# Four layers of attention, MLP and experts on eight cores: fewer keep-warm matmuls, epsilon inside the aggregate, 32-row score matmuls

## The chip, the cores and the metric

One Trainium2 chip, eight cores. Each core works on 2 of the 16 sequences, 128 tokens of 128 features, with all weights; the cores don't talk to each other. Everything is float32 but for the causal mask and the keep-warm operands, which are bfloat16. The metric is the device time of the slowest core in microseconds.

## What is computed

Four blocks one after the other, all with 16 heads of 8 features and layer norms over 128 features:

```
h = (x - mean) / sqrt(var + 1e-5) * g + b
L0: x += attn(ln1(x), causal, rope);  x += attn(ln2(x) against ctx, rope);  x += gelu(ln3(x) W1 + b1) W2 + b2
L1: x += attn(lnq(x) against lnkv(ctx));  x += silu(x W1 + b1) W2 + b2
L2: the 10 tokens of a sequence with the highest score are replaced by attn(x against ctx)
L3: x += attn(ln(x));  x += attn(ln(x) against ln(ctx));  x += sum over the 2 best of 8 experts of gate * expert(ln(x))
attn = softmax(q k^T / sqrt(8)) v, then the output projection
```

## The kernel before

The program has nine layers, in the order sa0, ca0, ff0, ca1, ff1, ca2, sa3, ca3, moe (sa is self attention, ca attention against the context, ff an MLP). Each depends on the one before, and there is one tile of 128 tokens, so nothing can be pipelined across layers. Each engine has its own instruction list, written out by hand in the order of the layers, with semaphores between them; an engine never takes a later instruction ahead of one that waits. SyncE issues the weight loads in the order of the layers; none is touched by the change.

An attention layer runs so:

1. `norm`, VectorE (L484 to L495): bn_stats over the tokens' features into `stats` (6 numbers), bn_aggr into `moments` (mean, variance), an add of epsilon into `var_eps` (L486). GpSimd raises it to -1/2 (`inverse_root`, L326). VectorE meanwhile copies x out of PSUM (L488), and TensorE begins the next sum, `residual` (L678 bias, L680 x, L682 bias of the values). Then VectorE makes `xhat` (L491), TensorE turns it (`turn`, L692), and VectorE scales it by g and b into `feat_self` (L495).
2. `project` (L713) makes the queries and, in self attention, the keys; in the layers with rope twice, for the turned partner. `place_queries` (L529) multiplies them with a half mask: the tile `queries` has, for each sequence, the queries twice along its free size, once with the features of the second half zeroed and once with those of the first. With rope, three VectorE operations (`rope`, L501 to L506) come ahead of it. The keys are spread in the same way over four slots, by ScalarE (L375), VectorE (L519) or GpSimd (L334).
3. Scores (L801): for each of 2 sequences and 2 strips of 64 features, one matmul of 64 rows, 128 columns (2 halves x 64 queries) and 256 moving columns (4 slots x 64 keys) into a PSUM bank of its own. The profile counts two instructions for each float32 matmul. In sa0 a matmul with the causal mask (L786) is ahead of it, after ScalarE's copy of the context (L415).
4. `shift`, VectorE (L540 maximum, L546 subtraction); ScalarE does the subtraction for bank 1 (L395). TensorE turns each bank (L823), ScalarE takes the exponential (L403), TensorE multiplies it with ones and with the values (L837, tiles of 32 columns), VectorE inverts the denominators (L552) and scales the heads (L556), TensorE projects them (L848).

TensorE would wait in many of these places. There `keep_warm` (L666) issues matmuls of zeros, 32 columns by 256 moving columns in bfloat16, whose result nobody reads. How many stand at each place is in the table `WARM`: `turn` ahead of the turn's wait, `h` ahead of the wait for `feat_self`, `q` ahead of the wait for the queries, `shift00` to `shift11` ahead of the transposes of each bank, `o0` ahead of the wait for the heads. There are 148 in all.

```
for _ in range(WARM[layer].get(wait, 0)):
    mm(bank[0:BLOCK_F, 0:WARM_N], zeros16[:, :].broadcast_to([P, BLOCK_F]), zeros16[:, :].broadcast_to([P, WARM_N]), start=True, stop=True)
```

In ca2 the queue of TensorE also holds the second product of ff1, half of it ahead of the scores and half behind them. In moe the eight experts follow each other with no wait to speak of.

Of the kernel before, what the change touches and what calls it, by code (L numbers as in the profile page):

```python
# [15 lines left out]
ALU = mybir.AluOpType  # L16
# [15 lines left out]
BLOCK = EVENS * SEQ  # L32
BLOCK_F = D // BLOCKS
HALF_F = EVENS * HD
FF = 512
CH = FF // P
EXPERTS = 8
# [58 lines left out]
for _n, _w in (("half", HALVES), ("slot", SLOTS), ("causal", SEQ), ("cos", SEQ), ("sin", SEQ), ("ones", 3 * HALF_F),  # L96
# [7 lines left out]


WARM = {
    "sa0": dict(turn=18, h=3, q=7, o0=6),
    "ca0": dict(turn=5, h=3, q=8, shift00=1, shift01=2, shift10=1, o0=6),
    "ff0": dict(turn=3, h=2),
    "ca1": dict(turn=3, h=3, q=3, shift01=1, shift10=1, o0=6),  # L110
    "ff1": dict(h=2),
    "ca2": dict(turn=3, shift01=1, shift10=1, o0=2),
    "sa3": dict(turn=8, h=3, shift00=1, shift01=2, shift10=1, o0=6),
    "ca3": dict(turn=3, h=3, q=3, shift00=1, shift01=2, shift10=1, o0=6),
    "moe": dict(turn=14, h=3),
}


def build(nc, x_in, ctx_in, weights, mlp_w, moe_w1, moe_w2, router_w, cols, rows, identity, tables, out):
    with ExitStack() as ctx:  # L120
        def sb(name, shape, dt=F32):
            return ctx.enter_context(nc.sbuf_tensor(name, shape, dt))
# [23 lines left out]
        ctx_sb = sb("ctx_sb", [P, D])  # L146
        xhat = sb("xhat", [P, D])
        ctx_hat = sb("ctx_hat", [P, D])
        stats, moments, var_eps, rstd = sb("stats", [P, 6]), sb("moments", [P, 2]), sb("var_eps", [P, 1]), sb("rstd", [P, 1])
        cstats, cmoments, cvar_eps, crstd = sb("cstats", [P, 6]), sb("cmoments", [P, 2]), sb("cvar_eps", [P, 1]), sb("crstd", [P, 1])  # L150

        feat = {k: sb(f"feat_{k}", [P, P]) for k in ("self", "ctx", "ctx1", "ctx3")}
        rope_q, rope_k = (sb(f"rope_{k}", [P, 3, SEQS_CORE, SEQ]) for k in "qk")
        queries = sb("queries", [P, SEQS_CORE, HALVES, SEQ])
        keys = sb("keys", [P, len(ATTNS), SEQS_CORE, SLOTS, SEQ])

        values = sb("values", [P, len(ATTNS), SEQS_CORE * BLOCKS, 3, HALF_F])
# [150 lines left out]
        @block.gpsimd  # L308
        def _(pool):
            chain = [0]  # L310

            def link(ins):

                chain[0] += 1
                ins.then_inc(pool_chain, 1)
                pool.wait_ge(pool_chain, chain[0])

            pool.memset(zeros16[:, :], 0.0).then_inc(warm_zeros_made, 1)  # L318
            link(pool.memset(minus_half[:, :], -0.5))
            pool.memset(gates[:, :], 0.0).then_inc(gates_cleared, 1)  # L320
            pool.memset(values[:, :, :, :, :].rearrange("p b g t f -> p (b g t f)"), 0.0).then_inc(zeros_made, 1)

            def inverse_root(l):

                pool.wait_ge(variance_ready, l + 1)
                pool.tensor_tensor(rstd[:, :], var_eps[:, :], minus_half[:, :], ALU.pow).then_inc(rstd_ready, 1)  # L326

            def spread_keys(name):

                a = ATTNS.index(name)  # L330
                pool.wait_ge(keys_roped, a + 1)
                pool.wait_ge(tables_loaded, 16)
                roped = rope_k[:, 2].rearrange("p s q -> p (s q)")
                pool.tensor_tensor(keys[:, a], spread(roped, SLOTS), mask("slot", SLOTS), ALU.mult).then_inc(keys_spread, 1)  # L334

            inverse_root(0)
            spread_keys("sa0")

            pool.wait_ge(cols_loaded, 16)
            pool.tensor_copy(score_wide[:, :], col("ca2", "score").broadcast_to([P, SEQ])).then_inc(columns_made, 1)  # L340
            spread_keys("ca0")
            inverse_root(NORMS.index("ca0"))
            pool.wait_ge(ctx_variance, 1)
            pool.tensor_tensor(crstd[:, :], cvar_eps[:, :], minus_half[:, :], ALU.pow).then_inc(ctx_rstd, 1)
            inverse_root(NORMS.index("ff0"))
            inverse_root(NORMS.index("ca1"))

            pool.wait_ge(tokens_chosen, 1)
            wait_x(pool, LAYER["ca2"])
            pool.tensor_tensor(x_kept[:, :], x_sb[:, :], chosen[:, 1:2].broadcast_to([P, D]), ALU.mult).then_inc(kept_ready, 1)  # L350
            for name in ("sa3", "ca3", "moe"):
                inverse_root(NORMS.index(name))
# [111 lines left out]
        def _(dve):  # L464
# [3 lines left out]
            def link(ins):  # L468

                chain[0] += 1  # L470
                ins.then_inc(dve_chain, 1)
                dve.wait_ge(dve_chain, chain[0])

            def norm(n):

                name = LAYERS[n]["name"]
                l = NORMS.index(name)
                if n == 0 or n - 1 == LAYER["ca2"]:
                    wait_x(dve, n)
                    src = x_sb[:, :]  # L480
                else:
                    dve.wait_ge(y_ready, n)
                    src = ps_y[:, 0:D]
                link(v.bn_stats(stats[:, :], src))  # L484
                link(v.bn_aggr(moments[:, :], stats[:, :]))
                v.tensor_scalar(var_eps[:, :], moments[:, 1:2], LN_EPS, None, ALU.add).then_inc(variance_ready, 1)  # L486
                if n > 0 and LAYERS[n - 1]["name"] in SAVED:
                    v.tensor_copy(x_sb[:, :], ps_y[:, 0:D]).then_inc(x_saved, 1)  # L488
                dve.wait_ge(rstd_ready, l + 1)
                wait_x(dve, n)  # L490
                v.tensor_scalar(xhat[:, :], x_sb[:, :], moments[:, 0:1], rstd[:, :], ALU.subtract, ALU.mult).then_inc(xhat_ready, 1)  # L491

                dve.wait_ge(h_turned, n + 1)
                dve.wait_ge(cols_loaded, 16)
                v.tensor_scalar(feat["self"][:, :], ps_turn, col(name, "g"), col(name, "b"), ALU.mult, ALU.add).then_inc(h_ready, 1)  # L495

            def rope(name, which, ps, parts):


                if (name, which) in COLUMN_BIAS:  # L500
                    v.scalar_tensor_tensor(parts[:, 0], by_seq(ps[:, 0:P]), col(name, "b" + which), angles("cos"), ALU.add, ALU.mult)  # L501
                    link(v.scalar_tensor_tensor(parts[:, 1], by_seq(ps[:, P:2 * P]), col(name, "b" + which + "r"), angles("sin"), ALU.add, ALU.mult))
                else:
                    v.tensor_tensor(parts[:, 0], by_seq(ps[:, 0:P]), angles("cos"), ALU.mult)
                    link(v.tensor_tensor(parts[:, 1], by_seq(ps[:, P:2 * P]), angles("sin"), ALU.mult))
                return v.tensor_tensor(parts[:, 2], parts[:, 0], parts[:, 1], ALU.add)  # L506

            def rope_keys(name):
                a = ATTNS.index(name)
                dve.wait_ge(k_projected, MADE.index(name) + 1)  # L510
                dve.wait_ge(tables_loaded, 16)
                dve.wait_ge(cols_loaded, 16)
                if a > 0:
                    dve.wait_ge(keys_spread, a)
                rope(name, "k", ps_k, rope_k).then_inc(keys_roped, 1)

            def place_keys(name):
                dve.wait_ge(k_projected, MADE.index(name) + 1)
# [2 lines left out]
            def place_queries(name):  # L521
                dve.wait_ge(q_projected, ATTNS.index(name) + 1)
                dve.wait_ge(tables_loaded, 16)
                if name in ROPED:
                    link(rope(name, "q", ps_q, rope_q))
                    src = rope_q[:, 2].rearrange("p s q -> p (s q)")
                else:
                    src = ps_q[:, 0:P]
                v.tensor_tensor(queries[:, :, :, :], spread(src, HALVES), mask("half", HALVES), ALU.mult).then_inc(queries_ready, 1)  # L529

            def shift(name):

# [23 lines left out]
                    v.tensor_tensor(heads_out[:, s], ps_s[:, s * STRIPS + 1, 0:SEQ], rden[:, s], ALU.mult).then_inc(o_normed, 1)  # L556

            v.memset(ones_row[:, :], 1.0).then_inc(ones_made, 1)

            norm(LAYER["sa0"])  # L560
            dve.wait_ge(tables_loaded, 16)
# [10 lines left out]
            shift("ca0")  # L572

            dve.wait_ge(ctx_loaded, 16)
            link(v.bn_stats(cstats[:, :], ctx_sb[:, :]))
            link(v.bn_aggr(cmoments[:, :], cstats[:, :]))
            v.tensor_scalar(cvar_eps[:, :], cmoments[:, 1:2], LN_EPS, None, ALU.add).then_inc(ctx_variance, 1)
            normalize("ca0")
            dve.wait_ge(ctx_rstd, 1)
            v.tensor_scalar(ctx_hat[:, :], ctx_sb[:, :], cmoments[:, 0:1], crstd[:, :], ALU.subtract, ALU.mult).then_inc(ctx_normed, 1)  # L580

            norm(LAYER["ff0"])
# [76 lines left out]
        def _(pe):  # L659
# [78 lines left out]
            def attention(name):  # L738
# [57 lines left out]
                    pe.wait_ge(keys_masked, [k for k in MADE if k not in ROPED and k != "sa3"].index(name) + 1)  # L796
                for s in range(SEQS_CORE):
                    for g in range(STRIPS):
                        f = slice(g * STRIP_F, (g + 1) * STRIP_F)
                        dst = ps_s[:, s * STRIPS + g, 0:SLOTS * SEQ]  # L800
                        mm(dst, queries[f, s].rearrange("p h q -> p (h q)"), keys[f, a, s].rearrange("p t k -> p (t k)"),  # L801
                           start=not b.get("causal"), stop=True).then_inc(scores_ready, 1)
                if b.get("topk"):
                    add_hidden("ff1", range(CH // 2, CH))
                if name in TWICE:
# [249 lines left out]
```

## Time and profile before

| | |
|---|---|
| median of 3 runs | 100.42 us (100.22 to 100.53) |
| the profiled execution | 100.34 us |
| its span, slowest core (0) | 98.5 us |
| spans of the other cores | 96.4 to 98.5 us |
| mean granted TensorE clock of core 0 | 0.998 |
| instructions, core 0 | 2428 |
| keep-warm matmuls | 148 |

The time of an execution holds the span and some 1.8 us around it. Times in the rows are microseconds from the start of the span, and durations of one instruction include its latency, so instructions in a row overlap; the distance of their starts is what each takes.

### The profile page before, as it was taken

How to read it: one execution, taken by the hardware profiler on the slowest of the kernel's cores; microseconds unless marked ns; L12 is line 12 of the kernel's file. 1: busy time of each engine (PE TensorE's matmuls, PEld its weight loads, DVE VectorE, ACT ScalarE, POOL GpSimd, SP SyncE). 2: the span in 40 equal slices, each digit the busy share in tenths (PEclk: the TensorE clock that was granted, in tenths of full speed). 3: DMA queues.
4: the chain of work that ended last, by engine and by line, in shares of the span. 5: the costliest groups of instructions: out<-in, count | busy, mean ns of one | idle time of the engine just before them, and what ended most of it. 6: DMA issues, size and time to landing. Idle time of an engine off the chain costs nothing.

```text
span 98.5 us, 2428 instructions; the slowest of 8 cores (96.4 to 98.5 us)
## 1 busy us (share of the span) xinstructions
PE 90.3 (92%) x988; PEld 66.9 (68%) x988; DVE 48.6 (49%) x164; ACT 43.7 (44%) x130; POOL 9.6 (10%) x20
## 2 busy tenths in 40 slices
PE   6989989998799989999999997799979999999990
PEld 4559747764476855476875784477646759999990
DVE  0338189526964143951178555755365735411221
ACT  1400344200789474591908102442317507888760
POOL 7404004200022020000000020002000020000000
PEclk9999999999999999999999999999999999999999
DMA  2799999999830000000000000000000000000000
GB/s 54 129 262 322 281 251 330 356 293 373 283 160 13 0 3 7 0 0 0 7 0 0 0 7 0 0 0 0 7 0 0 7 3 0 0 0 0 7 0 27
DMA packets 2891, 7.83 MB, mean 79 GB/s; under 512 B 576, under 2 KB 1600, under 8 KB 2624
## 3 DMA queue, kind: packets, MB, share of 16 engines
q1 hardware_dynamic: 2448, 7.50, 25.1%
q10 hardware_dynamic: 432, 0.17, 0.8%
q8 instruction: 8, 0.13, 0.5%
q14 instruction: 3, 0.02, 0.1%
HBM read 7.60 MB, written 0.07 MB: 78 GB/s over the span
## 4 chain that ended last, share of the span: by engine, by line
PE 64%; issue 13%; DVE 13%; DMA 5%; ACT 1%; POOLq 1%; POOL 1%; SPq 0%; DVEq 0%
PE ps_s L891 8%; PE ps_s L823 7%; PE ps_s L837 6%; PE ps_s L666 5%; PE ps_q L666 5%; DMA w_sb<-in_weights 5%; DVE row_max L540 4%; PE ps_q L908 4%; PE ps_k L908 4%; PE ps_s L801 4%; PE ps_y L678 3%; PE ps_y L848 3%; PE ps_q L713 3%; PE ps_s L869 2%; DVE feat_self L495 2%
## 5 line engine op out<-in xcount | busy, mean ns | idle before, releaser
L666 PE MATMUL ps_s<-zeros 128*32 128x256 bf16 x100 | 16.7, 305 | 1.0 <-POOL zeros L318 0.9
L453 ACT ACTIVATE hid_e<-ps_s,cols_sb 128x128 f32<-128x128 f32 x32 | 11.4, 367 | 6.1 <-PE ps_s L891 4.3
L395 ACT ACTIVATE shifted<-ps_s,row_max 128x64 f32<-128x64 f32 x24 | 5.6, 314 | 18.3 <-DVE row_max L540 18.3
L666 PEld LDWEIGHTS ps_s<-zeros 128*32 128x32 bf16 x100 | 9.0, 105 | 5.2 <-POOL zeros L318 0.9
L891 PE MATMUL ps_s<-feat_self,moe_sb 128*128 128x128 f32 x64 | 12.0, 277 | 0.1
L540 DVE TENSOR_REDUCE row_max<-ps_s 128x4 f32<-128x256 f32 x24 | 9.0, 416 | 5.8 <-PE ps_s L801 5.8
L823 PE MATMUL ps_s<-ident,shifted 128*128 128x128 f32 x48 | 9.2, 295 | 2.1 <-DVE shifted L546 1.6
L403 ACT ACTIVATE probs_t<-ps_s 128x256 f32<-128x256 f32 x24 | 8.6, 385 | 2.5 <-PE ps_s L823 2.4
L891 PEld LDWEIGHTS ps_s<-feat_self,moe_sb 128*128 128x128 f32 x64 | 9.5, 192 | 0.4 <-DVE feat_self L495 0.4
L552 DVE RECIPROCAL rden<-ps_s 128x64 f32<-128x64 f32 x12 | 6.7, 558 | 4.6 <-PE ps_s L837 4.3
L363 ACT ACT_TABLE_LOAD x6 | 7.7, 1283 | 2.2 <-issue 2.1
L666 PE MATMUL ps_q<-zeros 128*32 128x256 bf16 x48 | 8.5, 276 | 0.0
L823 PEld LDWEIGHTS ps_s<-ident,shifted 128*128 128x128 f32 x48 | 4.9, 140 | 5.3 <-DVE shifted L546 3.2
L801 PE MATMUL ps_s<-keys,queries 64*128 64x256 f32 x48 | 6.8, 402 | 1.0 <-DVE queries L529 0.9
L326 POOL TENSOR_TENSOR rstd<-var_eps,minus_half 128x1 f32<-128x1 f32 x7 | 3.8, 549 | 33.2 <-DVE var_eps L486 33.2
L546 DVE TENSOR_TENSOR shifted<-ps_s,row_max 128x256 f32<-128x256 f32 x18 | 6.9, 413 | 0.0
L385 ACT COPY values<-ps_h 64x128 f32<-64x128 f32 x4 | 1.0, 259 | 13.2 <-PE ps_h L726 13.1
L908 PE MATMUL ps_q<-moe_sb,hid_e 128*128 128x128 f32 x32 | 6.3, 278 | 0.0
L666 PEld LDWEIGHTS ps_q<-zeros 128*32 128x32 bf16 x48 | 4.1, 96 | 3.1 <-issue 2.7
L801 PEld LDWEIGHTS ps_s<-keys,queries 64*128 64x128 f32 x48 | 4.1, 186 | 2.6 <-DVE queries L529 2.0
L495 DVE TENSOR_SCALAR feat_self<-ps_h,cols_sb 128x128 f32<-128x128 f32 x7 | 2.9, 410 | 5.9 <-PE ps_h L692 4.9
L908 PE MATMUL ps_k<-moe_sb,hid_e 128*128 128x128 f32 x32 | 5.7, 277 | 0.0
(139 smaller groups left out, 136.6 us busy)
## 6 DMA issues: line engine op xcount, KB each, us to landing
moe_sb<-in_moe_w SPq DMA_DIRECT2D x2, 2048.0 KB, 18.9
w_sb<-in_weights SPq DMA_DIRECT2D x5, 256.0 KB, 10.8
mlp_sb<-in_mlp_w SPq DMA_DIRECT2D x2, 512.0 KB, 9.2
w_sb<-in_weights SPq DMA_DIRECT2D x1, 384.0 KB, 6.9
w_sb<-in_weights SPq DMA_DIRECT2D x1, 128.0 KB, 5.1
tables_sb<-in_tables SPq DMA_DIRECT2D x1, 120.0 KB, 5.6
tables_sb<-in_tables SPq DMA_DIRECT2D x1, 99.0 KB, 5.0
ident<-in_identity ACTq DMA_DIRECT2D x1, 64.0 KB, 3.0
```

What stands on the lines that cost most here:

```text
L363: nc.scalar.activation(act_junk[0:1, i:i + 1], ones_row[:, 0:1], func)
L403: nc.scalar.activation(probs_t[:, b], turned, ACT.Exp, scale=SCALE).then_inc(probs_ready, 1)
L453: nc.scalar.activation(hid_e[:, e % 2, c, :], ps_s[:, c, 0:P], ACT.Gelu, bias=col("moe", f"f{e}_{c}")).then_inc(expert_active, 1)
L540: v.tensor_reduce(row_max[:, b], scores[b % STRIPS], AX_X, ALU.max, negate=(b == ACT_BANK)).then_inc(row_max_ready, 1)
L546: v.tensor_tensor(shifted[:, b].rearrange("p (t k) -> p t k", t=SLOTS), scores[b % STRIPS], most, ALU.subtract).then_inc(shift_done, 1)
L552: v.reciprocal(rden[:, s], ps_s[:, s * STRIPS, 0:SEQ]).then_inc(den_inverted, 1)
L666: mm(bank[0:BLOCK_F, 0:WARM_N], zeros16[:, :].broadcast_to([P, BLOCK_F]), zeros16[:, :].broadcast_to([P, WARM_N]), start=True, stop=True)
L801: mm(dst, queries[f, s].rearrange("p h q -> p (h q)"), keys[f, a, s].rearrange("p t k -> p (t k)"), start=not b.get("causal"), stop=True). ...
L823: ins = nc.tensor.transpose(ps_s[:, bank, at:at + HALVES * SEQ], shifted[:, bank, j * BLOCK:(j + 1) * BLOCK], ident[:, :])
L837: ins = mm(ps_s[k * BLOCK_F:(k + 1) * BLOCK_F, s * STRIPS + (what is not None), 0:SEQ], cells[:, h * HALF_F:h * HALF_F + BLOCK_F], probs_t ...
L891: mm(ps_s[:, c, 0:P], moe1_sb[:, e, c * P:(c + 1) * P], feat["self"][:, :], start=True, stop=True).then_inc(expert_hidden, 1)
L908: ins = mm(ps_e[e % 2][:, 0:D], hid_e[:, e % 2, c, :], moe2_sb[:, e, c, :], start=(c == 0), stop=(c == CH - 1))
```

## The change

Epsilon is no longer added by an instruction: `stats` gets a second set of six numbers, with count 0 and a sum of squares of 128 epsilon, so that the aggregate over both gives the variance plus epsilon. The queries are no longer masked by half: a score matmul is split in two of 32 rows and 64 columns, one for each half, which write partitions 0 to 63 and 64 to 127 of the same bank. Of 148 keep-warm matmuls 59 stay.

```diff
 WARM = {
-    "sa0": dict(turn=18, h=3, q=7, o0=6),
-    "ca0": dict(turn=5, h=3, q=8, shift00=1, shift01=2, shift10=1, o0=6),
-    "ff0": dict(turn=3, h=2),
-    "ca1": dict(turn=3, h=3, q=3, shift01=1, shift10=1, o0=6),
-    "ff1": dict(h=2),
-    "ca2": dict(turn=3, shift01=1, shift10=1, o0=2),
-    "sa3": dict(turn=8, h=3, shift00=1, shift01=2, shift10=1, o0=6),
-    "ca3": dict(turn=3, h=3, q=3, shift00=1, shift01=2, shift10=1, o0=6),
-    "moe": dict(turn=14, h=3),
+    "sa0": dict(turn=18, h=3, o0=4),
+    "ca0": dict(turn=2, o0=4),
+    "ff0": dict(),
+    "ca1": dict(o0=4),
+    "ff1": dict(),
+    "ca2": dict(),
+    "sa3": dict(turn=4, o0=4),
+    "ca3": dict(o0=4),
+    "moe": dict(turn=12),
 }
...
-        stats, moments, var_eps, rstd = sb("stats", [P, 6]), sb("moments", [P, 2]), sb("var_eps", [P, 1]), sb("rstd", [P, 1])
+        stats, moments, rstd = sb("stats", [P, 2, 6]), sb("moments", [P, 2]), sb("rstd", [P, 1])
...
-        queries = sb("queries", [P, SEQS_CORE, HALVES, SEQ])
+        queries = sb("queries", [P, SEQS_CORE, SEQ])
...
-                pool.tensor_tensor(rstd[:, :], var_eps[:, :], minus_half[:, :], ALU.pow).then_inc(rstd_ready, 1)
+                pool.tensor_tensor(rstd[:, :], moments[:, 1:2], minus_half[:, :], ALU.pow).then_inc(rstd_ready, 1)
...
-                link(v.bn_stats(stats[:, :], src))
-                link(v.bn_aggr(moments[:, :], stats[:, :]))
-                v.tensor_scalar(var_eps[:, :], moments[:, 1:2], LN_EPS, None, ALU.add).then_inc(variance_ready, 1)
+                link(v.bn_stats(stats[:, 0, :], src))
+                v.bn_aggr(moments[:, :], stats[:, :, :].rearrange("p t c -> p (t c)")).then_inc(variance_ready, 1)
...
                 wait_x(dve, n)
+                dve.wait_ge(variance_ready, l + 1)
...
-                return v.tensor_tensor(parts[:, 2], parts[:, 0], parts[:, 1], ALU.add)
+                return v.tensor_tensor(dst, parts[:, 0], parts[:, 1], ALU.add)
...
                 if name in ROPED:
-                    link(rope(name, "q", ps_q, rope_q))
-                    src = rope_q[:, 2].rearrange("p s q -> p (s q)")
+                    rope(name, "q", ps_q, rope_q, queries[:, :, :]).then_inc(queries_ready, 1)
                 else:
-                    src = ps_q[:, 0:P]
-                v.tensor_tensor(queries[:, :, :, :], spread(src, HALVES), mask("half", HALVES), ALU.mult).then_inc(queries_ready, 1)
+                    v.tensor_copy(queries[:, :, :], by_seq(ps_q[:, 0:P])).then_inc(queries_ready, 1)
...
             v.memset(ones_row[:, :], 1.0).then_inc(ones_made, 1)
+            link(v.memset(stats[:, 1, :], 0.0))
+            link(v.memset(stats[:, 1, 2:3], D * LN_EPS))
...
-                        f = slice(g * STRIP_F, (g + 1) * STRIP_F)
-                        dst = ps_s[:, s * STRIPS + g, 0:SLOTS * SEQ]
-                        mm(dst, queries[f, s].rearrange("p h q -> p (h q)"), keys[f, a, s].rearrange("p t k -> p (t k)"),
-                           start=not b.get("causal"), stop=True).then_inc(scores_ready, 1)
+                        for h in range(HALVES):
+                            f = slice(g * STRIP_F + h * SLOT_F, g * STRIP_F + (h + 1) * SLOT_F)
+                            dst = ps_s[h * SEQ:(h + 1) * SEQ, s * STRIPS + g, 0:SLOTS * SEQ]
+                            ins = mm(dst, queries[f, s], keys[f, a, s].rearrange("p t k -> p (t k)"), start=not b.get("causal"), stop=True)
+                        ins.then_inc(scores_ready, 1)
```

The norm of the context is changed in the same way as `norm`: its statistics go through `stats` and `cmoments`, and `cvar_eps` goes.

## Rows read from the trace of the kernel before

**Rows 1.** The page's head and the granted clock in 40 slices.
```profile
span 98.5 us, 2428 instructions; the slowest of 8 cores (96.4 to 98.5 us)
...
PEclk9999999999999999999999999999999999999999
```

**Rows 2.** The chain that ended last, shares of the span by engine.
```profile
PE 64%; issue 13%; DVE 13%; DMA 5%; ACT 1%; POOLq 1%; POOL 1%; SPq 0%; DVEq 0%
```

**Rows 3.** The same chain in order of time: start, us, what.
```profile
10.61 0.88 PE ps_s L666 x7
...
19.87 0.66 PE ps_s L666 x5
...
36.55 0.43 PE ps_s L666 x3
...
42.49 1.19 PE ps_s L837 x64
...
45.88 0.32 PE ps_s L666 x2
...
58.09 0.99 PE ps_s L666 x8
```

**Rows 4.** The timeline, norm of ca1: start, us, engine, line, operation [idle before, releaser].
```profile
35.15 0.18 DVE L485 BATCH_NORM_AGGREGATE moments<-stats 128x2 f32<-128x6 f32 x1
35.37 0.15 DVE L486 TENSOR_SCALAR var_eps<-moments 128x1 f32<-128x1 f32 x1
35.44 0.28 DVE L488 COPY x_sb<-ps_y 128x128 f32<-128x128 f32 x1
35.60 0.55 POOL L326 TENSOR_TENSOR rstd<-var_eps,minus_half 128x1 f32<-128x1 f32 x1 [4.72 <-DVE var_eps L486]
...
36.16 0.39 PE L680 MATMUL ps_y<-x_sb,ident 128*128 128x128 f32 x2
36.19 0.35 DVE L491 TENSOR_SCALAR xhat<-x_sb,moments,rstd 128x128 f32<-128x128 f32 x1 [0.47 <-POOL rstd L326]
...
36.91 0.33 PE L692 MATMUL ps_h<-ident,xhat 128*128 128x128 f32 x1
```

**Rows 5.** The timeline, queries and scores of ca1.
```profile
37.74 0.49 PE L713 MATMUL ps_q<-feat_self,w_sb 128*128 128x128 f32 x2
...
38.27 0.42 DVE L529 TENSOR_TENSOR queries<-ps_q,tables_sb 128x256 f32<-128x256 f32 x1 [0.58 <-PE ps_q L713]
...
38.75 1.13 PE L801 MATMUL ps_s<-keys,queries 64*128 64x256 f32 x8
39.48 0.76 DVE L540 TENSOR_REDUCE row_max<-ps_s 128x4 f32<-128x256 f32 x2 [0.79 <-PE ps_s L801]
```

**Rows 6.** The timeline, queries of ca0.
```profile
22.89 0.43 DVE L529 TENSOR_TENSOR queries<-rope_q,tables_sb 128x256 f32<-128x256 f32 x1
```

**Rows 7.** The timeline, ahead of the scores of sa0.
```profile
10.97 0.27 ACT L415 COPY feat_ctx<-ps_s 128x128 f32<-128x128 f32 x1
...
11.42 0.61 PE L786 MATMUL ps_s<-causal,ident 128*128 128x256 bf16 x4
```

**Rows 8.** The timeline, shifts, transposes and output of ca3.
```profile
74.31 0.75 DVE L546 TENSOR_TENSOR shifted<-ps_s,row_max 128x256 f32<-128x256 f32 x2
...
75.06 0.66 PE L823 MATMUL ps_s<-ident,shifted 128*128 128x128 f32 x4
...
77.47 0.33 PEld L848 LDWEIGHTS ps_y<-w_sb,heads_out 128*64 128x64 f32 x4 [0.21 <-DVE heads_out L556]
```

**Rows 9.** The timeline, cold and warm matmuls; then two stretches with busy time and granted clock.
```profile
0.89 4.02 PE L666 MATMUL ps_s<-zeros 128*32 128x256 bf16 x18 [0.89 <-POOL zeros L318]
...
8.07 1.06 PE L713 MATMUL ps_q<-feat_self,w_sb 128*128 128x128 f32 x4
...
21.29 0.71 PE L713 MATMUL ps_q<-feat_self,w_sb 128*128 128x128 f32 x4
...
77.98 1.73 PE L666 MATMUL ps_s<-zeros 128*32 128x256 bf16 x14
...
96.20:98.10 1.90, 0.00 (x0) 0.00 (x0) 0.33 (x1) 0.00 (x0) 0.00 (x0) 1.00 0.12 35
98.10:98.50 0.40, 0.00 (x0) 0.00 (x0) 0.00 (x0) 0.00 (x0) 0.00 (x0) 0.50 0.00 0
```

More of the change, by code:

```diff
@@ L34 @@
 HALF_F = EVENS * HD
+SLOT_F = SLOTS * HD
 FF = 512
@@ L148, in build @@
         ctx_hat = sb("ctx_hat", [P, D])
-        stats, moments, var_eps, rstd = sb("stats", [P, 6]), sb("moments", [P, 2]), sb("var_eps", [P, 1]), sb("rstd", [P, 1])
-        cstats, cmoments, cvar_eps, crstd = sb("cstats", [P, 6]), sb("cmoments", [P, 2]), sb("cvar_eps", [P, 1]), sb("crstd", [P, 1])
+        stats, moments, rstd = sb("stats", [P, 2, 6]), sb("moments", [P, 2]), sb("rstd", [P, 1])
+        cmoments, crstd = sb("cmoments", [P, 2]), sb("crstd", [P, 1])
         feat = {k: sb(f"feat_{k}", [P, P]) for k in ("self", "ctx", "ctx1", "ctx3")}
         rope_q, rope_k = (sb(f"rope_{k}", [P, 3, SEQS_CORE, SEQ]) for k in "qk")
-        queries = sb("queries", [P, SEQS_CORE, HALVES, SEQ])
+        queries = sb("queries", [P, SEQS_CORE, SEQ])
         keys = sb("keys", [P, len(ATTNS), SEQS_CORE, SLOTS, SEQ])
@@ L343, in _ @@
             pool.wait_ge(ctx_variance, 1)
-            pool.tensor_tensor(crstd[:, :], cvar_eps[:, :], minus_half[:, :], ALU.pow).then_inc(ctx_rstd, 1)
+            pool.tensor_tensor(crstd[:, :], cmoments[:, 1:2], minus_half[:, :], ALU.pow).then_inc(ctx_rstd, 1)
             inverse_root(NORMS.index("ff0"))
@@ L495, in norm, with rope @@
                 v.tensor_scalar(feat["self"][:, :], ps_turn, col(name, "g"), col(name, "b"), ALU.mult, ALU.add).then_inc(h_ready, 1)
-            def rope(name, which, ps, parts):
+            def rope(name, which, ps, parts, dst):
                 if (name, which) in COLUMN_BIAS:
@@ L514, in rope_keys @@
                     dve.wait_ge(keys_spread, a)
-                rope(name, "k", ps_k, rope_k).then_inc(keys_roped, 1)
+                rope(name, "k", ps_k, rope_k, rope_k[:, 2]).then_inc(keys_roped, 1)
             def place_keys(name):
@@ L574, in _ @@
             dve.wait_ge(ctx_loaded, 16)
-            link(v.bn_stats(cstats[:, :], ctx_sb[:, :]))
-            link(v.bn_aggr(cmoments[:, :], cstats[:, :]))
-            v.tensor_scalar(cvar_eps[:, :], cmoments[:, 1:2], LN_EPS, None, ALU.add).then_inc(ctx_variance, 1)
+            link(v.bn_stats(stats[:, 0, :], ctx_sb[:, :]))
+            v.bn_aggr(cmoments[:, :], stats[:, :, :].rearrange("p t c -> p (t c)")).then_inc(ctx_variance, 1)
             normalize("ca0")
             dve.wait_ge(ctx_rstd, 1)
+            dve.wait_ge(ctx_variance, 1)
             v.tensor_scalar(ctx_hat[:, :], ctx_sb[:, :], cmoments[:, 0:1], crstd[:, :], ALU.subtract, ALU.mult).then_inc(ctx_normed, 1)
```

## The prediction

> **What bounds the kernel.** I began with the clock and the shares of the span. The PE clock row shows full speed in every slice [rows 1], so no matmul after the start is slow for a granted clock. The chain of work that ended last is 64% TensorE, 13% VectorE and 13% issue [rows 2]: the kernel is one long dependency chain of nine layers on 128 tokens a core, not an engine that is full. Then I read that chain in order of time, for the keep-warm matmuls of L666. It holds them again and again [rows 3]: seven at 10.61, five at 19.87, three at 36.55, two at 45.88, eight at 58.09. A matmul in the chain may still cost nothing, because TensorE was busy with it while something else was due, so for each site I read the timeline for what else ends there. Near no change is within 0.3%, 0.3 us here, about what a measurement of this kernel can tell.
>
> The profiled execution took 100.34 us with a span of 98.5 on the slowest core, 1.84 outside it; the median shown is 100.42. The sum is made against 100.34.
>
> **Part 1: epsilon in the aggregate.** In the norm of ca1 bn_aggr starts at 35.15, the add of epsilon at 35.37 and ends at 35.52, and GpSimd's power starts 0.08 later [rows 4]. Without the add the power can start 0.08 after bn_aggr's end (35.33): 35.41 in place of 35.60, so 0.19 earlier, and so are the copy of x and the normalize. An aggregate over 12 numbers in place of 6 may take some ns more; bounds 0 and its whole 0.18 again, I take 0.01, since its 6 numbers are far fewer than the 128 of the 0.28 us copy. The term is 0.18 where VectorE or GpSimd sets the turn. The two memsets fall into the start, where VectorE waits for x. The added waits on its own semaphore come after the wait for GpSimd's result and cost nothing; behind them is only the normalize.
>
> **Part 2: keep-warm before the turn.** In ca1 the last residual matmul starts at 36.16 (two of them, 0.11 apart, so the stream ends near 36.38); three keep-warm ones and a gap put the turn to 36.91, though xhat was ready at 36.54 [rows 4]. After: residual done at 36.20, xhat at 36.36, turn at 36.41. Gain 0.50, of which 0.18 is part 1. The same three matmuls stand in ff0 and ca3. There TensorE itself sets the turn (in ff0 its residual starts on the context's copy by ScalarE, in ca3 a bias projection is in front), so epsilon gives nothing but the removed matmuls and their gap give 0.5. ca0 keeps two of five: 0.33 + 0.18 = 0.51. sa3 keeps four of eight and then waits for xhat: 0.35. In moe 12 of 14 stay and xhat sets the turn: 0.19. ca2's turn: 0.15, as its input came 0.2 before TensorE took it. ff1's two in front of the hidden layer [rows 3], with their gap: 0.41. Sum of the turns: 0.50 + 0.5 + 0.5 + 0.51 + 0.35 + 0.19 + 0.15 + 0.41 = 3.11.
>
> **Part 3: the query wait.** In ca1 the projection starts at 37.74, the masked spread of the queries takes 0.42 from 38.27, the scores start at 38.75 [rows 5]. The three keep-warm matmuls there lie within that time and cost nothing; what covers them is VectorE's product, and if it shrinks to a copy (0.28, as the 128x128 copy from PSUM in [rows 4]) they would still just fit. Gain 0.14 in ca1, sa3, ca3. ca2 gets none: TensorE itself is behind there with the first half of ff1's product. In ca0 the spread goes altogether: 0.43 and its link [rows 6], 0.46; its eight keep-warm matmuls would then have been in the way, and they go too. In sa0 the queries were ready in time; the seven matmuls end late, and without them the causal matmuls start on ScalarE's copy of the context, which ends at 11.24, at 11.30 in place of 11.42 [rows 7]: 0.12. Sum: 3 x 0.14 + 0.46 + 0.12 = 1.00.
>
> **Part 4: the score matmuls.** Eight instructions of 64 rows become sixteen of 32 rows and 64 columns. Before, the first bank's maximum starts 0.73 after the first score matmul and all eight take 1.13 [rows 5]. Eight times 256 columns at the rate of 0.11 per 128 would be 1.72 of stream, so the two row halves already run at the same time. Four column tiles do so as well: 64 matmuls of 64 columns take 1.19 [rows 3], where one after the other 64 x 0.054 is 3.4. The four new tiles touch different rows and columns of the array, so I take the same total time, with the load of 64 columns in place of 128 visible once: 0.05 less. Bounds: 0.1 less, or each of the doubled instructions serial, 0.43 more to the first bank (two of 0.215). Taken 0.05 x 6 = 0.30.
>
> **Part 5: keep-warm between the transposes and before the output.** In ca3 the last two banks are shifted at 74.31 for 0.75 in all, so the first of them is there near 74.7, but both transposes start only at 75.06 [rows 8], behind two banks and a keep-warm matmul. Without it the last transpose waits for the shift alone, 0.17 earlier than its 75.28. So in ca0, sa3 and ca3 0.17; in ca1 and ca2 0.1 (fewer of them). The six before the output projection end before the heads: at 77.47 TensorE was released by heads_out [rows 8], so six or four is the same. ca2's two follow the residual instead and cost 0.34. Sum: 3 x 0.17 + 2 x 0.1 + 0.34 = 1.05.
>
> **Sum:** 3.11 + 1.00 + 0.30 + 1.05 = 5.46. 100.34 - 5.46 = 94.9 us. Misreading each gap by 0.05 at some 17 sites gives +-0.9: 94.0 to 95.8.
>
> **The clock, which is the real question.** 89 of 148 keep-warm matmuls go. That the clock can be low is in the trace: 18 keep-warm matmuls take 4.02 us at the start, 0.22 each, and 14 take 1.73 near the end, 0.12 each with the tail [rows 9]; the first are at 1.2 GHz, whatever the clock column gives there, the others at 2.4. It can fall too: the last matmul ends at 96.1 and the granted clock is 0.50 from 98.1 [rows 9]. What TensorE did before that fall was dense work, then 2.0 us of nothing. After the change the emptiest stretch is in ca0, from the end of its residual to its scores: 2.9 us (19.53 to 22.40 by the sums above) in which it does two keep-warm, one transpose and four projection matmuls, 0.75 us of stream. It is nowhere idle for 2.0 at a time; the longest single wait is about 0.9 (row maximum to first transpose, [rows 5]). That is why I hold a kept clock likelier, but the stretches of ca0, ff0 to ca1 and sa3 to ca3 come near to what preceded the fall.
>
> What a low clock costs: an attention layer has on its path some 6 residual, 1 turn, 2 to 4 projection, 2 score and 2 transpose matmuls, 16 steps of the head product and 4 output ones, about 2.9 us at the full rate, and as much again at half. Five layers give 14.5, the two MLPs with 0.11 x 40 another 4.3: 19 us over the 61 from 19 to 80, 0.31 per us of low clock.
>
> **Rivals.**
> (a) The clock falls once or twice in the thin stretches and comes back. The start shows how long it may stay low: at 8.07 four projection matmuls still take 1.06, where the same four take 0.71 at 21.29 [rows 9], so this core is slow until about 9. Five to nine us cost 1.5 to 2.8 a time: 96.4 to 98.5 us. For: the stretches named. Against: no single long wait.
> (b) Slower: the clock falls in ca0 and stays low through the attention layers, to the dense moe. The point from which it decides is 5.46 / 0.31 = 17.5 us of low clock. All 61 us would give 94.9 + 19 = 114; 20 to 35 us, as I hold likelier, 101 to 106. For: at half rate nothing is added to fill the waits. Against: half rate makes TensorE the busier in the same stretch, which at the start brought the clock up.
> (c) The two 32-row matmuls of one bank run one after the other. Before, the two row halves wrote different banks, and no row shows two row groups in one. Price: 0.43 to the first bank and up to 0.25 more where the second sequence's scores become late, plus the 0.05 not gained: 0.48 to 0.73 x 6 = 2.9 to 4.4, so 97.8 to 99.3 us. Against: the column tiles of the head product share a bank and do run together. The Trainium skill, TensorEngine Tiling (Array Packing), section Restrictions and Gotchas, says that different row tiles cannot access the same PSUM bank at the same time; by that rule this rival is what happens. It speaks of tiles that no run here shows, and I hold that diagonal tiles, whose outputs are in different partitions, escape it.
> (d) The removed matmuls all hid under other work and a later wait takes each gain: within 0.3% of 100.4. The turn of ca1 speaks against it.
>
> **Chances.** Forecast 0.64; (a) 0.16; (c) 0.09; (b) 0.08; (d) 0.03. Faster: 0.64 + 0.16 + 0.09 = 0.89; within 0.3% 0.03; slower 0.08. Range: from 94.0, the low end of the sum, to 98.5, the end of (a) and part of (c).
>
> **What would show it.** The turn of ca1 starts within 0.1 of xhat's end; the copy of the queries takes 0.28 and ca0 has none; row_max starts 0.68 after the first score matmul (1.1 or more is rival c); in the chain L666 shrinks to the first layer and the output sites; the rate of the residual matmuls, 0.11 each, holds through to 80 us and the clock row stays full. A residual matmul at 0.22 after 12 us is the clock, and would make the prediction wrong.

## The result and the profile after

The changed kernel takes 94.39 us (median of 4 runs, 94.09 to 95.41) where the kernel before takes 100.33: a ratio of 0.942, 95% interval 0.935 to 0.950. The forecast was 94.9. The profiled execution took 94.11 us, its span 92.3 on core 7.

The page after, its head, the clock row and the chain by engine; they answer to [rows 1] and [rows 2].

```profile
span 92.3 us, 2341 instructions; the slowest of 8 cores (90.9 to 92.3 us)
...
PE   6969689946997868999889975997599979999990
...
PEclk9999999999999999999999999999957999999999
...
PE 56%; issue 15%; DVE 12%; ACT 6%; DMA 5%; POOL 1%; POOLq 1%; ACTq 0%; DVEq 0%
```

TensorE's share of the chain went from 64% to 56%, its own row has few slices under 6 even so, and the clock row has a dip that was not there before. The view of all cores has it too:

```profile
core 0: 90.9 us, clock 1.000
core 1: 91.0 us, clock 1.000
...
core 3: 91.8 us, clock 0.981
core 4: 91.6 us, clock 0.981
...
core 7: 92.3 us, clock 0.982
```

Cores 0 to 2 kept the full clock, cores 3 to 7 lost it once each: 4, 5 and 6 from ca0 (core 4 from 20.8), 3 and 7 from ca3 (from 67 us). The busy time and the granted clock (the third number from the right) of core 7 before, in and after its fall:

```profile
63.60:67.00 3.40, 1.81 (x21) 0.81 (x18) 1.81 (x6) 0.54 (x3) 0.00 (x0) 1.00 0.00 0
67.10:70.40 3.30, 3.30 (x56) 2.56 (x60) 1.74 (x5) 2.81 (x8) 0.00 (x0) 0.50 0.02 5
70.50:73.90 3.40, 3.08 (x45) 2.05 (x34) 1.83 (x7) 0.63 (x2) 0.55 (x1) 1.00 0.00 0
```

In the stretch ahead of it TensorE did the end of one turn, two projection matmuls, the scores and their waits, 1.81 us busy of 3.40; then it ran at 1.2 GHz until 70.4 and was back at 2.4. What that cost is read from ca3's head product on core 7 (fallen) and on core 0 (not fallen), in the timeline:

```profile
67.03 2.17 PE L825 MATMUL ps_s<-ident,shifted 128*128 128x128 f32 x8 [0.74 <-DVE shifted L545]
...
71.38 0.61 PE L850 MATMUL ps_y<-w_sb,heads_out 128*64 128x128 f32 x4
```

```profile
66.50 0.44 PE L825 MATMUL ps_s<-ident,shifted 128*128 128x128 f32 x2 [0.74 <-DVE shifted L545]
...
69.92 0.61 PE L850 MATMUL ps_y<-w_sb,heads_out 128*64 128x128 f32 x4
```

From the first transpose to the output projection core 7 took 4.35 us, core 0 3.42: 0.93 for this fall. In 3.4 us at half rate 1.7 us can be lost, if TensorE alone is on the path; less was, as part of this path is VectorE's and ScalarE's. The falls in ca0 cost as much or less: from its first statistics to those of ff0 core 1, with a full clock, took 10.36 us, cores 4, 5 and 6 took 10.86, 10.80 and 11.28, so 0.50, 0.44 and 0.92.

The places that the forecast named, on core 7. ca0's queries and scores (to [rows 6]), in the timeline:

```profile
20.49 0.29 DVE L507 TENSOR_TENSOR queries<-rope_q 128x128 f32<-128x128 f32 x1
20.84 0.64 PEld L803 LDWEIGHTS ps_s<-keys,queries 32*64 32x64 f32 x16 [1.09 <-DVE queries L507]
20.84 1.09 PE L803 MATMUL ps_s<-keys,queries 32*64 32x256 f32 x16 [0.91 <-DVE queries L507]
21.53 0.76 DVE L539 TENSOR_REDUCE row_max<-ps_s 128x4 f32<-128x256 f32 x2 [0.75 <-PE ps_s L803]
```

The norm of ca1 (to [rows 4]) and its queries and scores (to [rows 5]), pieces of the chain of waits in order of time (start, length, engine, output, line):

```profile
31.77 0.22 DVE moments L486
...
32.64 0.36 DVE xhat L492
33.04 0.34 PE ps_h L693
...
34.40 0.30 DVE queries L528
34.74 0.67 PE ps_s L803 x8
35.44 0.77 DVE row_max L539 x2
```

The turn follows xhat's end (32.64 + 0.36 = 33.00) at 33.04, where 0.37 lay between before; no keep-warm matmul is in it. The aggregate takes 0.21 of VectorE for 12 numbers (0.22 in the chain), 0.18 before for 6. The queries take 0.30. In ca0 and in ca1 the first maximum starts 0.69 or 0.70 after the first score matmul, 0.73 before, and sixteen instructions take 1.09, eight took 1.13.

There is one more difference, of the profile before. Its slowest cores, 0 and 6, had come late to the full clock. The same four projection matmuls of sa0 on its core 6 and on its core 1, in the timeline:

```profile
6.43 1.22 PE L713 MATMUL ps_k<-feat_self,w_sb 128*128 128x128 f32 x4
```

```profile
6.00 0.73 PE L713 MATMUL ps_k<-feat_self,w_sb 128*128 128x128 f32 x4
```

Six cores before have spans of 96.4 to 97.1, the two late ones 98.5; in the profiled execution after, no core was late. The executions of the kernel before lie in two groups some 1.5 us apart, near 98.9 and near 100.4, by whether at least one of its eight cores comes late to the full clock or loses part of it later, so small effects are read below from the cores' spans and not from medians.

### The profile page after: what moved, and what is told of

Same layout as the page of the kernel before. It is cut to its first block, busy times and chain, and to the rows that moved or that the text cites. A ratio compares the mean times of both kernels' runs of the same rounds, so it can differ in the third digit from the quotient of the medians.

```text
span 92.3 us, 2341 instructions; the slowest of 8 cores (90.9 to 92.3 us)
## 1 busy us (share of the span) xinstructions
PE 77.3 (84%) x947; PEld 58.4 (63%) x947; DVE 45.9 (50%) x156; ACT 44.1 (48%) x130; POOL 9.6 (10%) x20
## 4 chain that ended last, share of the span: by engine, by line
PE 56%; issue 15%; DVE 12%; ACT 6%; DMA 5%; POOL 1%; POOLq 1%; ACTq 0%; DVEq 0%
PE ps_s L893 8%; PE ps_s L839 6%; PE ps_s L825 6%; DMA cols_sb<-in_cols 5%; ACT shifted L396 5%; DVE row_max L539 4%; PE ps_q L910 4%; PE ps_k L910 4%; PE ps_s L803 3%; PE ps_y L850 3%; DVE feat_self L496 3%; PE ps_q L714 2%; PE ps_s L871 2%; PE ps_y L679 2%; PE ps_y L885 2%
## 5 line engine op out<-in xcount | busy, mean ns | idle before, releaser
L825 PE MATMUL ps_s<-ident,shifted 128*128 128x128 f32 x48 | 10.0, 323 | 3.5 <-DVE shifted L545 2.2
L825 PEld LDWEIGHTS ps_s<-ident,shifted 128*128 128x128 f32 x48 | 5.4, 152 | 8.5 <-DVE shifted L545 5.3
L803 PE MATMUL ps_s<-keys,queries 32*64 32x256 f32 x96 | 6.6, 387 | 2.0 <-DVE queries L528 1.1
L667 PE MATMUL ps_s<-zeros 128*32 128x256 bf16 x39 | 7.0, 342 | 1.1 <-POOL zeros L319 0.9
L327 POOL TENSOR_TENSOR rstd<-moments,minus_half 128x1 f32<-128x1 f32 x7 | 3.8, 549 | 31.1 <-DVE moments L486 31.1
L667 PEld LDWEIGHTS ps_s<-zeros 128*32 128x32 bf16 x39 | 4.2, 119 | 3.0 <-POOL zeros L319 0.9
L839 PE MATMUL ps_s<-probs_t,tables_sb 128*32 128x64 f32 x192 | 5.6, 239 | 0.0
L803 PEld LDWEIGHTS ps_s<-keys,queries 32*64 32x64 f32 x96 | 3.1, 131 | 3.8 <-DVE queries L528 1.7
L839 PE MATMUL ps_s<-probs_t,values 128*32 128x64 f32 x192 | 5.1, 227 | 0.0
L376 ACT ACTIVATE keys<-ps_k,tables_sb 128x128 f32<-128x128 f32 x12 | 3.4, 371 | 3.3 <-PE ps_k L714 3.3
```

The lines of the kernel that those rows point to most:

```text
L803: ins = mm(dst, queries[f, s], keys[f, a, s].rearrange("p t k -> p (t k)"), start=not b.get("causal"), stop=True)
L825: ins = nc.tensor.transpose(ps_s[:, bank, at:at + HALVES * SEQ], shifted[:, bank, j * BLOCK:(j + 1) * BLOCK], ident[:, :])
L839: ins = mm(ps_s[k * BLOCK_F:(k + 1) * BLOCK_F, s * STRIPS + (what is not None), 0:SEQ], cells[:, h * HALF_F:h * HALF_F + BLOCK_F], probs_t ...
```

## The experiments

**The two halves of the change.** The first kernel is the changed one with `WARM` as before, the second the kernel before with the new `WARM`.

```diff
-    "ca0": dict(turn=2, o0=4),
+    "ca0": dict(turn=5, h=3, q=8, shift00=1, shift01=2, shift10=1, o0=6),
...
```

> The changed kernel with all 148 keep-warm matmuls back, so only epsilon in the aggregate and the unmasked queries with 32-row scores are left of the change. Theory (sites add up): of 100.3 us go 0.2 each in the turns of ca0, ca1 and moe, 0.45 for ca0's queries, 3 x 0.14 for the copies, 6 x 0.05 for the scores, some 1.7 in all: 98.6 us, clock full on every core. Rival (the VectorE edits carry most of the gain and the matmuls hid anyway): below 96.5.

It took 97.81 us (97.02 to 98.57; ratio 0.974, 0.964 to 0.985), spans 94.7 to 95.2 with a full clock, against 96.4 to 97.1: 1.8 for the arithmetic edits, where 1.7 was expected. The median is 0.8 below the expected one because I worked from an execution with two late cores. The rival is out.

> The kernel before with the new table of keep-warm matmuls alone. Theory: some 3.6 us less for the turns, ca2's output, the gaps between transposes and sa0, and 0 to 0.9 given back where a core's clock falls: 96.8 to 97.7 us; together with the other half it makes the whole gain of 5.9 within 0.5. Rival (matmuls hid anyway): above 99.

It took 98.53 us (97.56 to 99.13; ratio 0.977, 0.966 to 0.987), 0.8 above the upper end of the theory and 0.5 below the rival's 99. Its cores show why: the clock fell on all eight, on most of them twice or three times. Core 7, the stretches of the fallen clock and those between them:

```profile
19.70:23.00 3.30, 1.20 (x10) 0.73 (x9) 2.39 (x8) 0.40 (x2) 0.00 (x0) 1.00 1.03 353
23.10:26.40 3.30, 3.29 (x60) 2.49 (x63) 2.22 (x8) 2.80 (x8) 0.55 (x1) 0.50 1.00 305
26.50:36.70 10.20, 8.03 (x81) 6.17 (x75) 4.68 (x17) 6.95 (x22) 1.10 (x2) 1.00 0.17 62
36.80:40.10 3.30, 3.30 (x17) 2.57 (x14) 2.41 (x7) 1.15 (x5) 0.00 (x0) 0.50 0.00 0
40.20:70.80 30.60, 25.53 (x354) 18.47 (x353) 17.62 (x59) 12.97 (x42) 1.49 (x3) 1.00 0.01 2
70.90:74.20 3.30, 3.30 (x72) 2.72 (x72) 1.51 (x5) 2.69 (x6) 0.00 (x0) 0.50 0.02 5
```

Ahead of the first fall TensorE was busy for 1.20 of 3.30 us: in this kernel VectorE takes longer over ca0's queries, and the wait that the keep-warm matmuls left bare is 1.36 us, where it is 0.91 in the changed kernel. In the profiles the clock fell 17 times on the eight cores here, 6 of them in ca0 and 5 in ca1, and 5 times in the changed kernel, 3 of them in ca0 and none in ca1. So through the clock the halves are not independent: with the arithmetic edits the same thin table costs fewer falls. Which of the two edits does this was not run. The slowest core of this profile, 6, lost its clock first in sa0, from 7.9 to 14.7 us.

**Keep-warm matmuls only where they hide.** If the falls are what is missing, matmuls under waits that are longer than they take should give them back.

```diff
-    "ca0": dict(turn=2, o0=4),
-    "ff0": dict(),
-    "ca1": dict(o0=4),
+    "ca0": dict(turn=2, h=3, q=6, shift00=4, o0=4),
+    "ff0": dict(h=3),
+    "ca1": dict(h=3, q=3, shift00=2, o0=4),
...
-    "sa3": dict(turn=4, o0=4),
-    "ca3": dict(o0=4),
-    "moe": dict(turn=12),
+    "sa3": dict(turn=4, h=3, q=2, shift00=4, o0=4),
+    "ca3": dict(h=3, q=3, shift00=4, o0=4),
+    "moe": dict(turn=12, h=3),
```

> The changed kernel with keep-warm matmuls only where TensorE waits longer than they take: three ahead of feat_self, two to six ahead of the queries, two to four ahead of the first transpose. Theory: no core's clock falls within the span, and a fall cost about 0.9 us on a core, so 93.4 to 93.9 us against 94.4 for the changed kernel. Rival 1 (the falls cost nothing): 94.4. Rival 2 (the added matmuls get in the way): 94.8 or more, with a full clock.

No clock fell ahead of the last 0.2 us of a span. In the view of all cores of its profile:

```profile
core 0: 91.1 us, clock 1.000
core 1: 92.8 us, clock 1.000
core 2: 90.6 us, clock 1.000
...
die 0 (median of its cores): 91.2 us, clock 1.000
die 1 (median of its cores): 91.0 us, clock 1.000
```

The spans are 90.6 to 91.4, 0.6 below the changed kernel's in the median of eight (91.1 against 91.7), and the added matmuls cost nothing. But core 1 was late to the clock, its projection took the 1.22 us of a slow start, and it set the time: 94.69 us in the median, 93.45 once (ratio to before 0.940, 0.928 to 0.952), the same as the changed kernel within the intervals. The forecast number came in one run of four. That the falls cost time, and that these matmuls keep them off, is borne out by the spans; as a faster kernel it isn't shown.

The same table (with `q=8` in ca0) on the kernel before:

> The kernel before (epsilon added, queries masked, 64-row scores) with keep-warm matmuls only under longer waits, as in the run of that kind on the changed kernel. Theory (the table alone was slower than forecast because the clock fell two or three times on every core, not because the matmuls had hidden anyway): no falls, spans of cores with a full clock 92.9 to 93.5 against 96.4 to 97.1 before, median 95.0 to 96.9 us by how many runs meet another disturbance. Rival: spans of 95 or more with a full clock.

96.52 us (95.06 to 96.67; ratio 0.962, 0.958 to 0.967), six cores at 92.6 to 93.3 with a full clock from early on, two late ones at 94.6 and 94.9. The median of the six is 92.9 against 96.8, so 3.9 for the matmuls alone, and the rival, 95 or more, is out. With the 1.8 of the arithmetic edits this makes 5.7, and the kernel with both and no fall lies 96.8 - 91.1 = 5.7 below the kernel before: where the clock holds, the halves add up.

**No keep-warm matmul behind the start.** The changed kernel with only `"sa0": dict(turn=18, h=3)`, and then the same with `"moe": dict(turn=12)`.

> The changed kernel with no keep-warm matmul at all behind sa0's first twenty-one. Theory: ca0's two cost 0.3 on the path and the other thirty-six nothing, but the clock falls on more cores and more than once: 94.5 to 96.5 us, with lower mean clocks than the changed kernel's 0.98. Rival (the clock holds by the real work): 94.1.

98.08 us (97.14 to 98.20; ratio 0.978, 0.970 to 0.986): worse than the theory, and 3.7 above the changed kernel. The wait for moe's norm is the place: seven of the eight cores lost the clock there, and the eighth, core 6, has a span of 91.2 where they have 93.3 to 96.3. Core 7, in the timeline:

```profile
73.34 0.30 PE L693 MATMUL ps_h<-ident,xhat 128*128 128x128 f32 x1 [1.74 <-DVE xhat L492]
74.15 2.08 PE L893 MATMUL ps_s<-feat_self,moe_sb 128*128 128x128 f32 x8 [0.50 <-DVE feat_self L496]
```

And its three stretches there:

```profile
70.70:74.00 3.30, 0.92 (x5) 0.51 (x5) 1.75 (x8) 0.56 (x2) 0.55 (x1) 1.00 0.00 0
74.10:80.80 6.70, 6.65 (x31) 6.65 (x32) 1.70 (x10) 2.85 (x9) 0.00 (x0) 0.50 0.00 1
80.90:90.00 9.10, 9.10 (x84) 9.10 (x83) 2.03 (x7) 7.35 (x22) 0.00 (x0) 1.00 0.01 2
```

TensorE is idle for 1.74 us ahead of the turn, and the clock is low until 80.8, in the layer whose experts follow each other on TensorE with no wait to speak of: 31 matmuls fall into these 6.7 us, 84 into the next 9.1.

> The changed kernel with no keep-warm matmul but sa0's first twenty-one and the twelve ahead of moe's turn. Without those twelve it took 98.1, and seven of eight cores ran moe's first 5 us at the low clock. Theory: the twelve alone buy most of it back, 95.0 to 96.0 us. Rival (the missing ones of ca0, sa3 and of the output sites cost as much): 97 or more.

95.12 us (93.40 to 95.24; ratio 0.949, 0.938 to 0.959). The twelve matmuls ahead of moe's turn buy 3.0 us, and all the rest that the change kept behind the start 0.7 in the medians. On cores that keep the clock the rest buys nothing: cores 1 and 5 of this profile have 90.8 and 90.5, the changed kernel's cores 0 to 2 have 90.9 to 91.0.

**The start.** Five keep-warm matmuls at the start in place of three, four of them ahead of the wait for the first weights (`w`, a new place of the helper), so that a late weight does not leave TensorE idle.

```diff
-    "sa0": dict(turn=18, h=3, q=7, o0=6),
+    "sa0": dict(turn=18, h=1, q=7, o0=6, w=4),
...
                 if n == 0:
+                    keep_warm(name, "w", spare)
                     pe.wait_ge(w_loaded[name], 16)
```

> The kernel before with sa0's three keep-warm matmuls behind the wait for the weights made five, four of them ahead of that wait, so that TensorE isn't idle while they land. Theory (in the profile of the kernel before, cores 0 and 6 came to the full clock at about 9 to 10 us, the others at 5 to 6, and that alone makes them 1.5 to 2 us longer): every core comes up early and the slowest is near the others, 98.6 to 99.2 us. Rival (the weights' landing makes those cores late, not the clock): 100.4 as before.

99.23 us (98.86 to 100.52, 12 runs), just above the theory's range, with 99.48 for the kernel before in the same job (17 runs); ratio 1.000, 0.996 to 1.004. The edit does what it should: in the 12 runs no core with a full clock has a span above 97.5, while in 7 of the 17 runs without it at least one such core has 98.4 or more. But the time of its profiled execution was 100.24 all the same. Core 3, span 98.5, has this in moe:

```profile
70.00:85.90 15.90, 15.07 (x175) 12.05 (x174) 8.16 (x31) 8.99 (x26) 0.55 (x1) 1.00 0.01 2
86.00:98.00 12.00, 10.01 (x76) 9.79 (x74) 2.29 (x7) 6.41 (x18) 0.00 (x0) 0.81 0.03 7
```

A granted clock of 0.81 in the dense experts, on cores 2 and 3 (98.0 and 98.5, the others 96.2 to 97.1), costs about as much as a late start. Neither the theory nor the rival had it. The Trainium skill, TensorE: Matmul & The Clock Gate, Part 1, tells of a peak-current limiter that takes a die to 13/16 of the clock when three of its cores run dense matmuls; 13/16 is 0.81, so the value agrees, but here two cores of the die had it and cores 0 and 1 kept 1.00.

> The changed kernel with the same edit of the start. Theory: its profile had no core with a late clock, so little is to be had in its median: 93.9 to 94.5 us, a narrower spread of the runs, and against the kernel before with this edit a gain of 4.6 to 4.9, below the 5.5 of the sum by what the falls of the clock cost. Rival: no fall costs anything, then the distance to the kernel before with this edit is 5.5 or more.

94.47 us (94.20 to 95.10; ratio 0.953, 0.947 to 0.959), and 4.76 below the kernel before with the same edit, inside the 4.6 to 4.9 of the theory. Six of its eight cores lost the clock once, one of them in ca1.

> The changed kernel with the edit of the start and keep-warm matmuls only under longer waits. Theory: neither a late clock nor a fall, on any core: 93.0 to 93.5 us, about 0.9 below the changed kernel with the edit of the start. Rival: one of the two has no cost of its own, then 94.2 or more.

94.64 us (93.29 to 95.09; ratio 0.951, 0.943 to 0.959): only one run of six lies in the expected range. No core late, none fallen, but cores 0 and 1 at 0.81 from 80.8 to the end (spans 93.0 and 92.7, the others 91.0 to 91.6). The median is the one that the rival named, but for a reason that neither had: with the late start and the falls gone, the clock of 0.81 decides, in four of the six runs (two cores of one die with a mean clock of 0.974 to 0.976). The run without any of the three took 93.29, with all cores at 90.9 to 91.4.

**The arithmetic edits one by one**, on the kernel before.

> The kernel before with epsilon in the aggregate and nothing else of the change. Theory: it counts in the turns of ca0, ca1 and moe alone, 0.15 to 0.19 each, 0.5 us, and TensorE's own work hides it in the other norms. Rival (it counts in all seven norms): 1.1 to 1.3 us.

99.12 us (98.22 to 100.17; ratio 0.995, 0.992 to 0.998). The cores that weren't late have spans of 96.0 to 96.4 against 96.4 to 97.1, a median of 96.1 against 96.8: 0.7, between the theory's 0.5 and the rival's 1.1. The sites decide. From bn_stats to the turn core 1 takes 2.34 us in ca0 (2.54 before), 1.90 in ca1 (2.09) and 1.61 in moe (1.77), 0.55 in all, and no less than before in ff0, sa3 and ca3 (2.19, 1.94 and 2.44, before 2.20, 1.94 and 2.45). That is the theory. sa0's turn, which it left out, is 0.17 shorter too.

> The kernel before with the unmasked queries and the 32-row score matmuls alone. Theory: 0.45 in ca0, 0.14 in ca1, sa3 and ca3, 0.05 in each of six score stages, 1.2 us. Rival (32-row matmuls of one bank run one after the other): no gain, or up to 2 us slower.

99.34 us (97.88 to 100.22; ratio 0.999, 0.981 to 1.018), of which nothing can be told. The spans of the six cores that weren't late are 95.1 to 96.4, median 95.6, 1.2 below; over all six runs the median of such cores is 95.8, 0.9 below the 96.7 of the kernel before in the same job. The sites are steadier: from ca0's bn_stats to moe's core 2 takes 60.17 us before, 59.77 with epsilon alone, 59.13 with the queries alone and 58.73 with both (the first kernel of this section). So 0.40 and 1.04 add up to the 1.44 of both, and the first maximum follows the first score matmul by 0.69 or 0.70 in all six attention layers, 0.73 or 0.74 before.

## Why the prediction came out

*The sum.* 5.46 us were forecast on a core with a full clock. Core 1 kept it in both profiles, 96.4 and 91.0: 5.4. Site by site on that core, the distances between bn_stats, turn, first score, first maximum and output give: turns of ca0 0.54 (forecast 0.51), ff0 0.53 (0.5), ca1 0.48 (0.50), sa3 0.34 (0.35), ca3 0.53 (0.5), moe 0.17 (0.19); ff1 0.41 (0.41); ca0's queries 0.46 (0.46), copies 0.14 and 0.13 (0.14); scores 0.04 to 0.05 a layer (0.05). ca2's turn gained 0.05 where I had 0.15. Part 5 was sized too small: from the first maximum to the output projection ca0, sa3 and ca3 gained 0.26 and 0.27 where I had 0.17, ca1 0.20 where I had 0.1, ca2 0.48 where I had 0.44. In ca0 0.16 of it is the transposes, as forecast, and 0.06 the second head product, which I had not moved; 0.04 of it is lost again behind the output projection. sa0's 0.12 did not come: its causal matmuls start 0.14 after the end of the context's copy, where 0.19 lay before and I had 0.06, and on this core first score matmul and feat_self lie 0.31 further apart than before, its weights and context landing when they do. So the sum is right in part by offset: from the start to ca0's bn_stats core 1 lost 0.12 where 0.17 was forecast as a gain, and the layers behind brought 5.6 where 5.3 was forecast.

*The clock.* This step missed. I held a kept clock likeliest, at 0.64; it fell on five of eight cores, in two of the three stretches that I named, ca0 and sa3 to ca3. That is rival (a). The time lay at the forecast's number and not in (a)'s 96.4 to 98.5 because the price of (a) was sized too high: 0.44 to 0.94 us and not 1.5 to 2.8, since I took the length of a fall from the slow start, 5 to 9 us, and it was 3.4; at my 0.31 per us of low clock that is 1.05. (The 98.5 does not follow from my own prices either: one fall of 2.8 gives 97.7, two of 1.5 give 97.9 and two of 2.8 give 100.5.) My reason for a kept clock, that TensorE is never idle for long at a time, did not hold: in the stretches ahead of the five falls its longest wait was 0.91 us, and it was busy for 1.6 to 2.0 of some 3.4. What does decide is not shown. The busy time of the trace does not tell it either: core 3 kept the clock behind the first of the two stretches below, in ca0, which has the longer wait (0.91 against 0.74) and the less busy TensorE, and lost it behind the second:

```profile
18.90:22.30 3.40, 1.75 (x21) 0.98 (x22) 2.02 (x7) 0.46 (x3) 0.00 (x0) 1.00 0.96 308
...
63.30:66.70 3.40, 1.77 (x20) 0.96 (x20) 1.99 (x6) 0.54 (x4) 0.00 (x0) 1.00 0.00 0
```

*The base.* The sum was made against a slowest core that was late to the full clock for a reason that the change does not touch (the changed kernel has such cores too, in two of its four executions). I had seen that it was slow until about 9 us and took it as a property of the kernel; the sum does not set it against the other cores, where it is 5 to 6.3. So the 6.2 us between the slowest spans (98.5 and 92.3) are 5.8 (median of the six early cores before, 96.8, to core 1 after, 91.0), less the 1.3 by which core 7 lies above core 1 after (0.93 of it the fall), plus the 1.7 by which the late cores lie above the median before. So the near hit of 94.9 on 94.39 is in part luck: errors of opposite sign, a late core in the base and a fall in the result. How large the base's part is varies: the kernel before has medians of 100.33, 100.39, 99.48 and 100.40 in four jobs, by how many of its runs met a late core.

*Rival (b)*, a clock that stays low, happened in none of the kernels; the longest low stretches behind the first full clock were 6.8 us, in moe without keep-warm matmuls and on five cores elsewhere, in the kernels with the new table alone and with none but moe's. *Rival (c)*, 32-row tiles of one bank one after the other, is out: the first maximum comes 0.69 after the first score matmul, and serial tiles, at the prediction's 0.43, would put it past 1.1; all sixteen instructions take 1.09. The rule of the Trainium skill, TensorEngine Tiling (Array Packing), Restrictions and Gotchas, that different row tiles cannot use one PSUM bank at the same time, does not hold for these tiles, 32 rows by 64 columns each with their outputs in different partitions of the bank; here the measurement decides. *Rival (d)* is out by 5 us.

## What to carry to other kernels

Price each filler matmul by the wait it stands in: one under a longer wait cost nothing here and helped to hold the clock, one that ends after it is paid in full. Taking fillers away and shortening the other engines' part add up only while the clock holds; whether it holds depends on both, and short waits alone do not promise it. The filler worth most stood ahead of the dense layer, where a low clock cannot hide. And look at all cores before a sum is made against the slowest: ask whether what makes it the slowest is the kernel's or its own.

## What was not expected of the hardware

In the changed kernel a fallen clock came back after 3.4 us in ca0 and ca3 though TensorE did no more than its normal work there at half rate, and cost 0.44 to 0.94; in kernels with a thinner table or longer waits it stayed low for 6.8 us on some cores. A granted clock of 0.81 appeared in moe on two cores of a die in several kernels, before and after, and cost them 1.2 to 1.8 us. What decides which cores meet it stays open.
